# Attention kernel over groups of four batches: the steady loop walks two groups at a time instead of one

**Profile.** The page is one execution under the profiler, slowest core; times in us unless marked ns, Lnnn a source line. Parts: engine busy times, 40 slices in busy tenths (PEclk is TensorE's granted clock), DMA queues, the critical chain, the costliest instruction groups (busy, mean ns, idle before and its releaser), DMA issues.

```text
span 423.3 us, 13499 instructions; the slowest of 8 cores (420.9 to 423.3 us)
## 1 busy us (share of the span) xinstructions
PE 411.4 (97%) x4828; PEld 363.4 (86%) x4828; DVE 359.7 (85%) x818; ACT 298.4 (70%) x1342; POOL 301.7 (71%) x581
## 2 busy tenths in 40 slices
PE   8899999999999999999999999999999999999985
PEld 7776889898998989899898989989898998877764
DVE  1888888988899898988889888998889988777776
ACT  4944766866786686777678667766867776678883
POOL 4913878778767877877787787687778776666672
PEclk9999999999999999999999999999999999999999
DMA  7426665766756676656656766665766545455672
GB/s 182 136 84 163 149 171 155 188 159 182 189 150 167 169 190 181 169 150 174 179 159 192 182 169 174 163 157 166 196 178 167 157 101 134 129 149 151 166 179 98
DMA packets 104948, 68.26 MB, mean 161 GB/s; under 512 B 71857, under 2 KB 88498, under 8 KB 104882
## 3 DMA queue, kind: packets, MB, share of 16 engines
q1 hardware_dynamic: 104882, 67.40, 60.6%
HBM read 17.04 MB, written 16.78 MB: 80 GB/s over the span
## 4 chain that ended last, share of the span: by engine, by line
PE 86%; POOL 4%; ACT 3%; DVE 3%; DMA 2%; issue 1%; SPq 0%; DVEq 0%
PE s_banks L558 15%; PE o_bank L594 15%; PE t_banks L572 12%; PE qk_bank L533 10%; PE qk_bank L534 7%; PE qk_bank L535 6%; PE vru_banks L544 6%; PE vru_banks L545 6%; PE vru_banks L546 6%; ACT attn L329 2%; POOL x_lo L262 2%; DMA x_in<-x 2%; POOL attn L273 1%; DVE neg_max L407 1%; DVE qk L378 1%
## 5 line engine op out<-in xcount | busy, mean ns | idle before, releaser
L273 POOL TENSOR_SCALAR attn<-attn,row_inv,unary 128x128 f32<-128x128 f32 x504 | 219.0, 451 | 99.6 <-DVE row_inv L413 99.6
L329 ACT ACTIVATE attn<-s_banks,neg_max 128x128 f32<-128x128 f32 x472 | 165.8, 377 | 95.6 <-DVE neg_max L407 94.7
L329 ACT ACTIVATION_READ_ACCUMULATOR attn<-s_banks,neg_max 128x1 f32 x472 | 101.9, 216 | 0.0
L378 DVE TENSOR_TENSOR qk<-qk_bank,offset 128x512 f32<-128x512 f32 x128 | 88.3, 690 | 15.4 <-PE qk_bank L535 6.3
L407 DVE TENSOR_REDUCE neg_max<-s_banks 128x4 f32<-128x512 f32 x118 | 75.9, 684 | 21.7 <-PE s_banks L558 21.7
L262 POOL TENSOR_TENSOR x_lo<-x_in,x_hi 128x512 fp32r<-128x512 f32 x64 | 81.6, 1279 | 14.7 <-ACT x_hi L305 14.6
L394 DVE TENSOR_TENSOR vr<-vru_banks,bvru 128x512 f32<-128x512 f32 x120 | 81.2, 677 | 4.4 <-PE vru_banks L546 3.0
L594 PE MATMUL o_bank<-v,attn_t 128*64 128x64 f32 x2048 | 73.8, 225 | 1.1 <-ACT attn_t L323 0.7
L594 PEld LDWEIGHTS o_bank<-v,attn_t 128*64 128x64 f32 x2048 | 65.0, 138 | 9.1 <-issue 1.7
L544 PE MATMUL vru_banks<-wvru_hi,x_lo 128*128 128x258 f32 x240 | 68.9, 287 | 2.1 <-DVE u_logit L400 1.2
L323 ACT COPY attn_t<-t_banks 128x512 f32<-128x512 f32 x123 | 68.2, 632 | 2.3 <-PE t_banks L572 2.3
(11 more groups left out here) (65 smaller groups left out, 437.9 us busy)
## 6 DMA issues: line engine op xcount, KB each, us to landing
x_in<-x SPq DMA_DIRECT2D x64, 256.0 KB, 3.5
qk<-qk SPq DMA_DIRECT2D x128, 128.0 KB, 2.9
v<-vr SPq DMA_DIRECT2D x128, 128.0 KB, 3.1
out<-o_sb SPq DMA_DIRECT2D x64, 256.0 KB, 2.7
wvru<-w_vru SPq DMA_DIRECT2D x1, 129.0 KB, 2.1
wqk<-w_qk SPq DMA_DIRECT2D x1, 128.0 KB, 5.1
b_row<-b_vru SPq DMA_DIRECT2D x1, 1.0 KB
bqk<-b_qk SPq DMA_DIRECT2D x1, 2.0 KB, 4.9
```

What stands on the lines that cost most here:

```text
L273: last = nc.gpsimd.tensor_scalar(attn[:, c % ATTN_RING, g, b, :], attn[:, c % ATTN_RING, g, b, :], row_inv[:, c % ROW_RING, g, b:b + 1], u ...
L329: last = nc.scalar.activation(attn[:, c % ATTN_RING, g, b, :], score_banks(c)[:, g * BANK + b * N:g * BANK + (b + 1) * N], ACT.Exp, bias=n ...
L378: nc.vector.tensor_tensor(qk[:, s % QK_RING, which, :, 0:NH + 1:2, :].rearrange("p b g f -> p g b f"), qk_bank[:, :].rearrange("p (b g f) ...
```

**Starting point.**

| | before |
|---|---|
| median of 3 runs | 425.55 us (423.89 to 425.67) |
| profiled execution: its own time | 425.1 us |
| profiled execution: its span (slowest core, from first to last instruction) | 423.3 us |
| TensorE matmul busy | 411.4 us, 97% |
| VectorE busy | 359.7 us, 85% |
| GpSimd busy | 301.7 us, 71% |
| ScalarE busy | 298.4 us, 70% |
| share of TensorE in the chain that ended last | 86% |
| granted TensorE clock | 1.000 |

**Task.**

```python
unary_weight = softmax(inputs @ unary_w.T + unary_b, axis=1).reshape(bs * n_head, -1, 1)
query = (inputs @ wq_w.T + wq_b).reshape(bs * n_head, -1, dph)     # a reshape, not a split by heads:
key   = (inputs @ wk_w.T + wk_b).reshape(bs * n_head, -1, dph)     # a "row" is half a token
value = (inputs @ wv_w.T + wv_b).reshape(bs * n_head, -1, dph)
mu_query = query - query.mean(axis=1, keepdims=True)
mu_key = key - key.mean(axis=1, keepdims=True)
pair_weight = softmax(einsum('bnd,bmd->bnm', mu_query, mu_key) / sqrt(dph), axis=2)
attn = unary_weight + pair_weight
output = (attn @ value).reshape(bs, -1, attn_dim) + inputs @ res_w.T + res_b
```

**Change tried.** For the first 56 groups (`SINGLE = GROUPS - SPAN`) a slot now holds two groups, s and s + 1. TensorE does the scores of two groups, the output products of two groups, and then the values and projections of both in turn; the transposes of the pair stand ahead of the second key projection and behind it, in the same slot as their scores. PSUM banks are handed round to match: scores of even groups go to `t_banks`, odd ones to `s_banks`; transposes alternate between `vru_banks` and `t_banks`; output products alternate between `qk_bank` and `o_bank`; second value pairs use `s_banks`. The DMA queue, GpSimd, ScalarE and VectorE get the same slots of two. The last 8 groups keep slots of one. The amount of work per group is the same.

```diff
         def value_banks(u, pair):
-            return s_banks if u < SPAN and pair == 1 else vru_banks
+            return s_banks if pair == 1 else vru_banks
 
         def score_banks(c):
-            return vru_banks if late(c) and c % 2 == 1 else s_banks
+            if c % 2 == 1:
+                return s_banks
+            return vru_banks if late(c) else t_banks
+
+        def turn_banks(d):
+            return vru_banks if d % 2 == 0 and not late(d) else t_banks
+
+        def output_bank(d):
+            return qk_bank if d % 2 == 0 and d < LATE - 2 else o_bank
...
 # VectorE, one slot
+            for s in range(0, SINGLE, 2):
+                j, ca, cb, da, db, ua, ub = s % SPAN, s - 3, s - 2, s - 5, s - 4, s + SPAN, s + SPAN + 1
+                if exists(ca):
+                    maxima(ca)
+                if exists(cb):
+                    maxima(cb)
+                if exists(ca):
+                    inverse(ca, 0)
+                if exists(da):
+                    output(da)
+                if exists(db):
+                    output(db)
+                if exists(ca):
+                    inverse(ca, 1)
+                values(ua, 0)
+                wait(dve, offset_ready, span(s))
+                centre(s, QUERY)
+                if exists(cb):
+                    inverse(cb, 0)
+                values(ua, 1)
...
+                centre(s, KEY)
...
+                if exists(cb):
+                    inverse(cb, 1)
+                values(ub, 0)
+                centre(s + 1, QUERY)
+                values(ub, 1)
...
+                centre(s + 1, KEY)
...
+                for u in (s + SPAN + 2, s + SPAN + 3):
+                    if exists(u) and not on_scalar(u):
+                        sums(u)
...
 # TensorE, one slot (before: scores(c), weighted(d), project(s, QUERY), values(u, 0),
 #                    turn_attn(t, 0), turn_attn(t, 1), project(s, KEY), values(u, 1))
+            for s in range(0, SINGLE, 2):
+                j, ua, ub = s % SPAN, s + SPAN, s + SPAN + 1
+                if exists(s - 3):
+                    scores(s - 3)
+                if exists(s - 2):
+                    scores(s - 2)
...
+                    weighted(s - 5)
+                if exists(s - 4):
+                    weighted(s - 4)
+                values(ua, 0)
+                wait(pe, o_copied, s - 3)
+                project(s, QUERY)
+                values(ua, 1)
...
+                project(s, KEY)
...
+                values(ub, 0)
+                project(s + 1, QUERY)
+                values(ub, 1)
+                if exists(s - 3):
+                    turn_attn(s - 3, 0)
+                    turn_attn(s - 3, 1)
+                project(s + 1, KEY)
+                if exists(s - 2):
+                    turn_attn(s - 2, 0)
+                    turn_attn(s - 2, 1)
```

More of the change, by code:

```diff
@@ L226, in _ @@
                 load(t)
-            for s in range(FIRST, GROUPS + 5):
-                e, ahead = s - 5, s + SPAN + X_RING
-                if exists(s - 3) and s % 2 == 1:
+            for s in range(FIRST + 1, 0):
+                load_on(s + SPAN + X_RING)
+            for s in range(0, SINGLE, 2):
+                if s >= 2:
                     token_values(s - 3)
-                if exists(e):
-                    sp.wait_ge(o_copied, e + 1)
-                    sp.dma_start(out[e], o_sb[:, e % OUT_RING, :, :]).then_inc(out_stored[e % OUT_RING], DMA)
-                if exists(s):
[L238 to L248, removed]
+                for t in (s + SPAN + X_RING, s + SPAN + X_RING + 1):
+                    if exists(t):
+                        load_on(t)
+                if exists(s - 5):
+                    store(s - 5)
+                if exists(s - 4):
+                    store(s - 4)
+                cross(s)
+                cross(s + 1)
+            for s in range(SINGLE, GROUPS + 5):
+                if s % 2 == 0 and exists(s - 3):
+                    token_values(s - 3)
+                store(s - 5)
+                if exists(s):
+                    cross(s)
             for r in range(OUT_RING):
@@ L289, in constants @@
                 nc.gpsimd.tensor_scalar(b_centred[:, KEY:], b_centred[:, KEY:], 1.0 / NH, None, ALU.mult).then_inc(constants_ready, 1)
-            for s in range(FIRST, GROUPS + 3):
-                if exists(s + SPAN + 1):
-                    low_part(s + SPAN + 1)
+            for s in range(FIRST, 0):
+                low_part(s + SPAN + 1)
                 if s == FIRST + 3:
                     constants()
+            low_part(SPAN + 1)
+            for s in range(0, SINGLE, 2):
                 if exists(s - 3):
                     weights(s - 3)
+                if exists(s - 2):
+                    weights(s - 2)
+                for a in (s + SPAN + 2, s + SPAN + 3):
+                    if exists(a):
+                        low_part(a)
+            for c in range(LATE, GROUPS):
+                weights(c)
         @block.scalar
@@ L332, in exponentials, with token_exponentials, split @@
                 last.then_inc(exp_done, 1)
[L334 to L339, removed]
+            def token_exponentials(s):
+                act.wait_ge(u_max_ready, span(s))
+                for h in range(NH):
+                    nc.scalar.activation(u_exp[:, h, :], logits_turned(s)[:, h, :], ACT.Exp,
+                                         bias=u_neg_max[:, h:h + 1], scale=1.0,
+                                         accum_out=u_sum[:, h:h + 1]).then_inc(u_exp_done, 1)
+            def split(a):
+                high_part(a)
+                if on_scalar(a):
+                    sums(a)
+            for s in range(FIRST, 0):
+                split(s + SPAN + 1)
                 if s == FIRST + 2:
@@ L344, in _ @@
                     nc.scalar.copy(wqk_hi[:, :, :], wqk[:, :, :]).then_inc(wqk_hi_ready, 1)
[L345 to L356, removed]
+            split(SPAN + 1)
+            for s in range(0, SINGLE, 2):
+                for c in (s - 3, s - 2):
+                    if exists(c):
+                        exponentials(c, 0)
+                        exponentials(c, 1)
+                if s % SPAN == 0:
+                    token_exponentials(s)
+                for a in (s + SPAN + 2, s + SPAN + 3):
+                    if exists(a):
+                        split(a)
+                for t in (s - 3, s - 2):
+                    if exists(t):
+                        attn_t_copy(t, 0)
+                        attn_t_copy(t, 1)
+            for s in range(SINGLE, GROUPS):
+                if s % SPAN == 1:
+                    token_exponentials(s)
+                exponentials(s - 3, 0)
+                exponentials(s - 3, 1)
+                if s > SINGLE:
+                    attn_t_copy(s - 4, 0)
+                    attn_t_copy(s - 4, 1)
             for c in (GROUPS - 3, GROUPS - 2, GROUPS - 1):
@@ L438, in attn_t_copy @@
                                       t_banks[:, pair * BANK:(pair + 1) * BANK]).then_inc(attn_t_share_copied, 1)
[L440 to L467, removed]
@@ new lines, in token_weights_copy, with offsets @@
+            def token_weights_copy(s):
+                dve.wait_ge(unary_turned, span(s))
+                nc.vector.tensor_copy(unary[:, s // SPAN % 2, :, :], weights_turned(s)).then_inc(unary_copied, 1)
+            def offsets(n, s):
+                dve.wait_ge(mean_ready, span(n))
+                wait(dve, qk_copied, 2 * (n - SPAN))
+                nc.vector.scalar_tensor_tensor(
+                    offset[:, n // SPAN % 2, :, :, :].rearrange("p w g b -> p w (g b)"),
+                    means(s),
+                    -1.0 / N,
+                    b_centred[:, :].unsqueeze(2).broadcast_to([A, 2, NH * SPAN_BS]),
+                    ALU.mult, ALU.add).then_inc(offset_ready, 1)
@@ L468, in _ @@
+            for s in range(FIRST, 0):
+                u = s + SPAN
                 if exists(u):
                     values(u, 0)
[L470 to L478, removed]
-                    values(u, 1)
[L480 to L488, removed]
+                    values(u, 1)
@@ L489, in _ @@
                 if s < -1 and not on_scalar(u + 1):
                     sums(u + 1)
+            offsets(0, -1)
+            for s in range(0, SINGLE, 2):
+                j, ca, cb, da, db, ua, ub = s % SPAN, s - 3, s - 2, s - 5, s - 4, s + SPAN, s + SPAN + 1
[17 more added lines that the diff above has]
+                values(ua, 1)
+                if j == 2:
+                    token_weights_copy(s)
+                centre(s, KEY)
+                if j == 0:
+                    token_maxima(s)
+                if j == SPAN - 2:
+                    offsets(s + 2, s)
+                if exists(cb):
[3 more added lines that the diff above has]
+                values(ub, 1)
+                if j == 0:
+                    token_weights(s)
+                centre(s + 1, KEY)
+                if s == 0:
+                    sums(SPAN)
```

(152 more changed lines are left out.)

79 lines of the change are left out of this document (60 added, 19 removed).

**Forecast.** TensorE, 97% busy, was taken to bound the steady loop. Waits of 0.56 us less 0.35 saved, some 0.2 us more for each of 28 pairs, add 5 to 6 us; a little given back makes 430 us, range 417 to 437.

**After the run.** Slower: a run takes 5.7% more time than it did.

The changed kernel is slower: 449.47 us (449.06 to 450.08, 4 runs) against 425.38, a ratio of 1.0574, 95% interval 1.0555 to 1.0593. The forecast was 430 us. Ratios leave out executions in which the cores of one die showed a lower granted clock (one of the five behind the 443.87 us of the first experiment, 443.65 us without it).

A forecast was written before the change was run, and what follows sets the result against it.

The forecast's parts named there:

- the steady loop: TensorE bounds it, 97% busy, one group about 6.09 us; only a shorter TensorE sequence or a new wait moves the end.
- Two waits of about 0.28 us in each pair: First key and second query wait for VectorE's copy out of the qk bank: 0.95 us against 0.71, plus semaphore.
- The first query's wait for the second output copy: At the first query projection of a pair: its wait is nearly hidden by 0.8 us of value matmuls.
- Fewer changes of matmul kind: In TensorE's sequence each change costs about 0.10 us; fewer save 0.2 to 0.4 us a pair, about 0.35.
- Some 0.2 us more for each of 28 pairs: Net over the pairs: 0.56 us of waits less 0.35 saved, times 28, makes 5 to 6 us.
- VectorE's 85% load: VectorE, at 85% load, has little left to catch up with.

The follow-up runs named there:

- the first experiment: Changed kernel with the crossing copies of group 0 issued ahead of the two input loads in the first slot of two: 443.87 us, ratio 1.0446.

**Why the prediction was wrong.**

The change made the kernel slower by 24.1 us (425.38 to 449.47). The main cause is that, with two groups side by side, projections follow one another too closely in the one PSUM bank that they share: TensorE waits for VectorE's copy out of it, and a pair of groups without token work takes 12.64 us instead of 12.18. Once the multiplication named below was out of the way, a second bank for one projection of each pair took 12.4 us off the 50 groups from group 3 to group 53: 306.6 us instead of 319.0 (309.6 in the kernel before). The run with the second bank also had the DMA queue reordered, which by itself changed nothing there (325.6 us against 325.5 in the changed kernel). The other two causes were not in the prediction at all: the first scores wait 7.05 us for the crossing copies (DMA copies that move queries and keys between the two halves of the partitions), which stand behind loads in the queue, and once in 8 groups a VectorE multiplication for the token weights takes 2.40 us instead of 0.41 because it meets two GpSimd subtractions.

On the profiled cores, 23.1 us apart, the loss divides so: 8.3 us ahead of group 3, 6.5 us between groups 3 and 53 that went when the multiplication was moved, 9.5 us there that stayed, and 1.2 us that come back in the tail. With all three causes undone and the pairs kept, the kernel took 423.48 us, a ratio of 0.9952 to the one before.

The prediction summed only the waits at the bank less a saving on TensorE, 5 to 6 us. The direction and the mechanism of this part were right and its size was too small, 9.5 us; the 14.8 us of the start and of the multiplication were put at nothing without a reason. Without these two the time would have been about 435 us (449.5 less 14.8), inside the range of 417 to 437. That the direction came out right rests on the part that was summed.

- *Only the steady loop was summed.* This is the step that failed most. The prediction read the order of TensorE and VectorE and passed over that of the DMA queue, although the change puts two loads ahead of the crossing copies. The first load waits for sums that are made at the end of the slot, so the copies came late; 7.05 us of idle time and then 2.75 us at half clock followed. With the crossing copies of group 0 moved ahead of the loads the kernel took 443.87 us, with those of group 2 as well 440.39: 9.1 us were this, and the scores of group 3 started at 52.8 us instead of 61.5 (53.2 in the kernel before).
- *Nothing was said on GpSimd.* GpSimd's program too went to pairs, so that two subtractions of 1.26 us stand back to back where there had been one, and the multiplication for the token weights, with both inputs in SBUF, now fell upon them. It began at 241.61, GpSimd's two subtractions ended at 243.73 and it ended at 244.01. With it moved to where GpSimd is idle it took 0.41 us and the kernel 443.23, 6.2 us less. The Trainium skill, page "SBUF — State Buffer", section "SBUF: two separate sides", says that VectorE and GpSimd share a port pair as an exclusive lock, which a VectorE operation with two SBUF inputs takes against a GpSimd operation that reads SBUF, and that the loser is fully blocked. The trace agrees that it was blocked, and here it waited for both subtractions, not only for the one under way.
- *Two waits of about 0.28 us in each pair, since a projection comes only 0.71 us of value matmuls behind the one before it, and VectorE's copy frees the bank after 0.95.* Right in kind, size and place: 0.30 and 0.24 us in the trace. It was shown from both sides. With the first key of a pair in another bank, the order unchanged, plain pairs fell to 11.9 us. In the kernel before, with only the transposes moved behind the key projection, the key waited 0.30 us too, a group took 6.48 us instead of 6.09, and the kernel 458.11 us.
- *The first query's wait for the second output copy is nearly hidden.* Too small: 0.18 us in each plain slot. The waits of a plain pair are 0.72 us in all, not 0.56.
- *Fewer changes of matmul kind save 0.2 to 0.4 us in a pair, about 0.35.* Within the bounds, but below the value used: the matmul sequence without the waits takes 11.92 us (12.64 less 0.72) against 12.18, a saving of 0.26. Scores and output products side by side got shorter, together by 0.36 us (4.36 to 4.00 for two groups), and values by 0.06, but the transposes ahead of the scores took 0.17 us more. The four projections did not change, 3.17 us against 3.18: before, each stood behind another kind and took 0.82 or 0.77 us; now three take 0.79 to 0.81 behind a wait, where one that followed value matmuls without a wait, in the run with a second bank, took 0.70.
- *Some 0.2 us more for each of 28 pairs.* A plain pair lost 0.46 us. The others lost 0.2 to 0.3, with the slot behind the multiplication aside: in the kernel before their token work had already made them 12.36 and 12.57 us long, and in the changed kernel they take 12.64 and 12.77. Part of the token work now falls into waits, so 0.46 must not be multiplied by all pairs either.
- *VectorE's 85% load leaves little to catch up with.* Not the limit in plain slots: before each of these copies VectorE was itself idle for about 0.3 us, and with the extra bank it kept up with 11.9 us.

The three do not simply add. Alone they gave 9.1 us (with the copies of both groups moved), 6.5 (the bank) and 6.2 (the multiplication). The bank and the multiplication hang together: with the bank alone the multiplication met GpSimd for 2.9 us, and the slot behind it grew from 14.05 to between 14.21 and 15.68 us. With all three, of the crossing copies only those of group 0, 26.0 us came back. All three with those of group 2 as well was not tried.

**What to carry to other kernels.**

When work of two iterations is put side by side, list for every PSUM bank the time from one writer to the next, and compare it with pipeline latency plus copy plus signal: here 0.26 + 0.69 + 0.06 us against 0.71 us of other work. A projection that has to wait then also starts slowly: it took 0.80 us, against 0.70 for one that did not wait. Then read the new order of every queue, the DMA queue and the first slots above all: a copy that the next slot needs must not stand behind a load that waits for the end of this one. And look where VectorE operations with two SBUF inputs land against GpSimd's long ones, since a shift of two microseconds can turn 0.4 us into 2.4.

**What the runs showed of the hardware.**

- A VectorE multiplication of 32 x 256 from SBUF took 0.41 us in the middle of a run of GpSimd's short scalings (0.45 us each, the kernel before at 227.57), and that run of eight took 3.65 us instead of 3.46. Beside a GpSimd subtraction of 1.26 us it ended 0.27 to 0.28 us after the subtraction did: it took 1.52 and 1.65 us beside one, 2.40 and 2.90 us beside two back to back, and did not get in between the two. In two of these cases the trace lists the multiplication 0.10 us ahead of the subtraction, so which of them started first is not settled.
- The way round one PSUM bank: VectorE's copy started 0.26 us after the last 512-column matmul gave way to the next, took 0.69 us, and the next projection into the bank started 0.06 us after its end (211.87 to 211.93).
- Scores (64-row matmuls) straight behind transposes started 0.17 us later than the transposes' own pace, 0.97 us for eight instead of 0.80; a change of kind into scores cost about 0.10 us behind value matmuls (0.81 us of values instead of 0.71).
- After 7 us without a matmul the granted clock was 0.50, and 16 score matmuls took 2.01 us instead of 1.09. With the crossing copies of group 0 moved ahead of the loads, the clock fell after a wait of 3.24 us too (0.66 on average from 44 to 49 us).
